# Cross-attention and experts: queries of chunks 2 to 7 from an x that is loaded with features on partitions

**Trace summary.** One profiled execution on the slowest core, in us unless ns is written; L12 is line 12 of the kernel. 1 busy time (PEld: TensorE's weight loads), 2 busy tenths in 40 slices (PEclk: granted clock), 3 DMA queues, 4 the chain that ended last, 5 costly groups with the idle time before them and its releaser, 6 DMA issues.

```text
span 168.1 us, 4409 instructions
## 1 busy us (share of the span) xinstructions
PE 161.1 (96%) x1694; PEld 135.1 (80%) x1694; DVE 129.6 (77%) x382; ACT 123.5 (73%) x257; POOL 73.2 (44%) x123
## 2 busy tenths in 40 slices
PE   7999989999999999999999999999999999996991
PEld 5887759878898798797987868779868986984890
DVE  0869969979798798786956988989878952993552
ACT  3285889977989789989997997779578966805800
POOL 2353591784563862835844064507340640204000
PEclk9999999999999999999999999999999999999999
DMA  5999440020010200000000000000030030003003
GB/s 180 361 333 377 151 125 4 2 66 0 25 43 4 62 0 4 0 4 6 0 0 4 6 0 0 0 4 0 19 108 4 0 125 0 0 4 125 0 0 125
DMA packets 7219, 9.54 MB, mean 57 GB/s; under 512 B 672, under 2 KB 5152, under 8 KB 7200
## 3 DMA queue, kind: packets, MB, share of 16 engines
q1 hardware_dynamic: 6704, 8.69, 15.4%
q10 hardware_dynamic: 496, 0.59, 1.0%
HBM read 7.18 MB, written 2.10 MB: 55 GB/s over the span
## 4 chain that ended last, share of the span: by engine, by line
PE 93%; DVE 3%; ACT 2%; issue 0%
PE bank L284 47%; PE bank_s L284 24%; PE bank L538 13%; PE bank L294 3%; DVE p_sb L883 2%; PE bank L462 2%; PE bank L525 1%; PE bank L528 1%; ACT e_sb L689 1%; PE bank L481 1%; PE bank_s L538 1%; PE bank L488 1%; DVE y_sb L1054 0%; DVE y_sb L1059 0%; ACT g_sb L777 0%; ACT hs_ct L773 0%
## 5 line engine op out<-in xcount | busy, mean ns | idle before, releaser
L883 DVE TENSOR_SCALAR p_sb<-e_sb,e_cap 128x512 f32<-128x512 f32 x32 | 20.4, 663 | 4.4 <-ACT e_sb L689 4.1
L689 ACT ACTIVATE e_sb<-bank_s 128x512 f32<-128x512 f32 x32 | 17.5, 603 | 2.8 <-PE bank_s L284 2.6
L284 PE MATMUL bank_s<-qbd,kt_sb 64*128 64x128 f32 x256 | 18.6, 285 | 0.2 <-ACT e_sb L689 0.2
L284 PEld LDWEIGHTS bank_s<-qbd,kt_sb 64*128 64x128 f32 x256 | 15.5, 187 | 3.3 <-issue 2.1
L661 ACT ACTIVATE kt_sb<-bank,bk_par,const_sb 128x256 f32<-128x256 f32 x30 | 14.8, 603 | 4.0 <-PE bank L284 4.0
L649 ACT ACTIVATE qbd<-bank,bq_place,const_sb 128x256 f32<-128x256 f32 x30 | 14.5, 564 | 3.7 <-PE bank L284 3.6
L284 PE MATMUL bank<-wo_sb,ctxn 128*128 128x256 f32 x64 | 15.8, 390 | 0.0
L777 ACT ACTIVATE g_sb<-bank_s,const_sb 128x512 f32<-128x512 f32 x16 | 10.9, 686 | 6.4 <-PE bank_s L284 6.3
L538 PE MATMUL bank<-wup_hi,gc_hi 128*128 128x256 f32 x60 | 15.0, 289 | 0.0
L538 PE MATMUL bank<-wup_lo,gc_hi 128*128 128x256 f32 x60 | 14.7, 280 | 0.0
L1065 DVE TENSOR_TENSOR g_sb<-g_sb,bank 128x512 f32<-128x512 f32 x10 | 6.5, 685 | 9.5 <-PE bank_s L284 5.0
(11 more groups left out here) (176 smaller groups left out, 470.1 us busy)
## 6 DMA issues: line engine op xcount, KB each, us to landing
ctx_sb<-in_ctx_t SPq DMA_DIRECT2D x8, 256.0 KB, 2.8
out_y<-y_sb SPq DMA_DIRECT2D x7, 256.0 KB, 2.2
x_sb<-in_x SPq DMA_DIRECT2D x1, 1024.0 KB, 5.8
x_sb<-in_x SPq DMA_DIRECT2D x1, 512.0 KB, 6.9
wdn_sb<-in_wdn SPq DMA_DIRECT2D x1, 512.0 KB, 6.2
wup_sb<-in_wup SPq DMA_DIRECT2D x1, 512.0 KB, 7.0
bgb_sb<-in_rows_bgb SPq DMA_DIRECT2D x1, 384.0 KB, 6.0
x_sb<-in_x ACTq DMA_DIRECT2D x1, 256.0 KB, 3.6
```

Source lines behind the costliest of these rows:

```text
L284: return nc.tensor.matmul(o, w, m, start=first, stop=last)
L689: nc.scalar.activation(e_sb[:, b % 2, :].rearrange("p (h r q) -> p r h q", h=KT, r=2), src[:, b % 2], ACT.Exp, scale=SCORE_SCALE).then_inc ...
L883: V.tensor_scalar(p_sb[:, b, :, :, :].rearrange("p h j s -> p (h j s)"), e_sb[:, b % 2, :], e_cap[:, bass.ds(c * BPC + b, 1)], E_LO, ALU.m ...
```

**Old kernel.**

- median of three runs: 170.62 us
- the profiled execution's own time: 169.97 us
- span of the profile: 168.1 us
- PE busy: 161.1 us (96%)
- PEld busy: 135.1 us (80%)
- DVE busy: 129.6 us (77%)
- ACT busy: 123.5 us (73%)
- POOL busy: 73.2 us (44%)
- share of PE in the chain that ended last: 93%
- load of 256 KB of context, issue to landing: 2.8 us

**Task.**

```python
# x: 32 x 64 x 256, ctx: 32 x 64 x 256, all float32
def layer(x, ctx, mask, ...):
    h = (x - mean(x)) / sqrt(var(x) + 1e-5)            # over the 256 features
    q, k, v = h @ Wq.T + bq, ctx @ Wk.T + bk, ctx @ Wv.T + bv   # 16 heads of 16
    p = softmax(clip(where(mask, q @ k.T / 4, -1e4), -50, 50))
    d = clip(rs, 0, 0.3) * ((p @ v) @ Wo.T + bo)
    x = x + layernorm(d) * gamma + beta
    h2 = (x - mean(x)) / sqrt(var(x) + 1e-5)
    # 8 experts of 256 -> 64 -> 256 with exact gelu, the best two of each token weighted, and a shared one
    w = top2_softmax(h2 @ gate.T)
    return x + sum_e w_e * (gelu(h2 @ wd_e.T + bd_e) @ wu_e.T + bu_e) + gelu(h2 @ ws_d.T + bs_d) @ ws_u.T + bs_u
```

**Change tried.** For chunks 2 to 7 x is also loaded with features on partitions (`x_t`, laid out on the host from x). The rows of 1/std are written to memory and read back, broadcast over the partitions. GpSimd multiplies the loaded x by them, ScalarE rounds the product and VectorE subtracts for the rest. The mean is taken out through the weights: two matmuls of TensorE form minus the mean over input features of the query weights, which VectorE adds to them before it splits them. The normalised h and its transposes go for chunks 2 to 7. The rounding of the context of chunks 3 to 7 moves from VectorE to ScalarE; GpSimd waits for the four capped blocks of chunk 0 before its first subtraction; the split of the shared up weights moves from chunk 1 to chunk 6, and the down and up weights are loaded later. In the last group of the experts the broadcast of the combine weights stands behind down(2), and ScalarE takes the parts behind gelu(0).

```diff
+        xt_sb = (h_sb[:, :, :].rearrange("p t d -> p (t d)").rearrange("p (k t) -> p k t", k=KT), ht_sb[:, :, :])
+        rstd_rows = nc.dram_tensor("rstd_rows", ((NCH - 2) * CH,), f32).ap()
+        mean_of = sb("mean_of", [P, 1])
...
+        r_sb = g_sb[:, :, :].rearrange("p m t -> p (m t)")[:, 0:(NCH - 2) * CH]
...
+            def load_xt(c):
+                nc.sync.dma_start(xt_sb[c % 2], x_t[c - 2]).then_inc(xt_in[c % 2], 16)
+
+            def write_rstd(c, end):
+                nc.sync.dma_start(rstd_rows[(c - 2) * CH:(end - 2) * CH].rearrange("(n p) -> p n", p=P),
+                                  rstd1[:, c * TPC:end * TPC],
+                                  allow_slow_non_contiguous=True).then_inc(r_out, 16)
+
+            def read_rstd(c, end):
+                of = slice((c - 2) * CH, (end - 2) * CH)
+                nc.sync.dma_start(r_sb[:, of], rstd_rows[of].unsqueeze(0)
+                                  .broadcast_to([P, (end - c) * CH])).then_inc(r_in, 16)
...
+            nc.sync.dma_start(w5_sb[:, :, :], w5).then_inc(w5_in, 16)
+            for dst, src in ((wsg_sb[:, :, :], wsg), (sel_f[:, :], sel_d)):
                 nc.sync.dma_start(dst, src).then_inc(ffn_w_in, 16)
 
-            for c in range(3, NCH):
-                if c == 3:
-                    sp.wait_ge(v_psum, 2)
-                else:
-                    sp.wait_ge(ctx_lo_ready, c - 3)
-                load_ctx(c)
+            sp.wait_ge(t_psum, 2)
+            load_xt(2)
+            sp.wait_ge(p_pw1, 3)
+            write_rstd(2, 4)
+            sp.wait_ge(q_psum, 1)
+            load_xt(3)
+            sp.wait_ge(r_out, 16)
+            read_rstd(2, 4)
+            sp.wait_ge(v_psum, 2)
+            load_ctx(3)
+            for dst, src in ((wdn_sb[:, :, :], wdn), (wup_sb[:, :, :], wup)):
+                nc.sync.dma_start(dst, src).then_inc(ffn_w_in, 16)
+            sp.wait_ge(ctx_lo_ready, 1)
+            load_ctx(4)
+            sp.wait_ge(ht_lo_ready, 1)
+            load_xt(4)
...
                     values(c + 1)
+                    if c == 0:
+                        mean_of_queries()
                 else:
                     shared_and_gates(0)
                 weigh(c, 2)
                 weigh(c, 3)
                 denominators(c)
-                if c + 2 < NCH:
-                    transpose_h(c + 2)
-                elif not nxt:
+                if not nxt:
                     logits_to_tokens(0)
+
+            def mean_of_queries():
+                pe.wait_ge(mean_set, 1)
+                for k in range(KT):
+                    done = matmul(b_t[:, 0:H], mean_of[:, :].broadcast_to([P, P]), wq_sb[:, k, :],
+                                  k == 0, k == KT - 1)
+                done.then_inc(wq_mean, 1)
...
                     transpose_h2(2 * g + 3)
                     if g:
                         combine_to_rows(g)
-                else:
-                    broadcast_combine(g)
                 down(g, 2)
                 if g == 0:
                     combine_to_rows(g)
+                elif not nxt:
+                    broadcast_combine(g)
                 down(g, 3)
                 if nxt:
...
+            def round_ht(c):
+                act.wait_ge(xs_ready, c - 1)
+                nc.scalar.activation(ht_hi[:, :, :], xt_sb[c % 2], ACT.Copy).then_inc(ht_hi_ready, 1)
+
+            def round_ctx(c):
+                act.wait_ge(ctx_in[c % 2], 16 * (c // 2 + 1))
+                act.wait_ge(v_psum, c - 1)
+                nc.scalar.activation(ctx_hi[:, c % 2, :, :], ctx_sb[:, c % 2, :, :],
+                                     ACT.Copy).then_inc(ctx_hi_ready, 1)
...
                 if 0 < c < NCH - 2:
-                    normalise(c + 2)
+                    round_ctx(c + 2)
                 elif c == NCH - 2:
                     normalise2(0)
                     normalise2(1)
-                if c == 0:
-                    normalise(2)
-                elif nxt:
...
                 gelu(g, 0)
+                if not nxt:
+                    take_parts(g)
                 gelu(g, 1)
                 if nxt:
                     take_h2t(2 * g + 2)
@@ -793,14 +858,12 @@
                     if g:
                         take_rows(g)
                         take_parts(g)
-                else:
-                    take_parts(g)
-                    round_weighed(g, 0)
                 gelu(g, 2)
                 if g == 0:
                     take_rows(g)
                     take_parts(g)
                 if not nxt:
+                    round_weighed(g, 0)
                     round_weighed(g, 1)
                 gelu(g, 3)
                 if nxt:
...
             def rest_of_ht(c):
                 dve.wait_ge(ht_hi_ready, c - 1)
-                V.tensor_tensor(ht_lo[:, :, :].rearrange("p k t -> p (k t)"), b_t[:, :],
-                                ht_hi[:, :, :].rearrange("p k t -> p (k t)").bitcast(f32),
+                V.tensor_tensor(ht_lo[:, :, :], xt_sb[c % 2], ht_hi[:, :, :].bitcast(f32),
                                 ALU.subtract).then_inc(ht_lo_ready, 1)
...
+            def centre_queries():
+                dve.wait_ge(wq_mean, 1)
+                V.tensor_tensor(wq_sb[:, :, :], wq_sb[:, :, :],
+                                b_t[:, 0:H].unsqueeze(1).broadcast_to([P, KT, H]),
+                                ALU.add).then_inc(wq_centred, 1)
+                dve.wait_ge(wq_centred, 1)
...
-                    round_projection(wq_hi, wq_sb)
                     rest_of_projection(1, wk_hi, wk_lo, wk_sb)
-                    rest_of_projection(2, wq_hi, wq_lo, wq_sb)
                     bias_of_out()
...
-                if 0 < c < NCH - 2:
-                    round_ctx(c + 2)
+                if c == 0:
+                    centre_queries()
+                    round_projection(wq_hi, wq_sb)
+                    rest_of_projection(3, wq_hi, wq_lo, wq_sb)
...
+            def scale_xt(c):
+                pool.wait_ge(xt_in[c % 2], 16 * (c // 2))
+                pool.wait_ge(r_in, 16 * (1 + (c > 3) + (c > 6)))
+                G.tensor_tensor(xt_sb[c % 2], xt_sb[c % 2],
+                                r_sb[:, (c - 2) * CH:(c - 1) * CH].unsqueeze(1).broadcast_to([P, KT, CH]),
+                                ALU.mult).then_inc(xs_ready, 1)
+                pool.wait_ge(xs_ready, c - 1)
...
                     coef_x(2)
+                    pool.wait_ge(p_ready, BPC)
                     rest_of_ctx(2)
+                    scale_xt(2)
                     rest_of_projection(1, wv_hi, wv_lo, wv_sb)
                 elif c < NCH - 1:
                     add_beta(c - 1)
-                if c == 1:
-                    pool.wait_ge(ffn_w_in, 16 * 5)
-                    split_shared_up()
...
                     weights_rest(5, 3, wup_hi[:, 2:4, :], wup_lo[:, 2:4, :], wup_sb[:, 2:4, :])
+                if 0 < c < NCH - 2:
+                    scale_xt(c + 2)
                 for n in STATS_IN.get(c, ()):
...
+    d["x_t"] = d["x"].reshape(NCH, CH, KT, P).transpose(0, 3, 2, 1)[2:]
```

More of the change, by code:

```diff
@@ L41, with xattn_moe @@
 C_N = C_RS + 1
-def xattn_moe(nc, x, ctx_t, mask_t, wq, wk, wv, wo, rows_bgb,
+def xattn_moe(nc, x, x_t, ctx_t, mask_t, wq, wk, wv, wo, rows_bgb,
               wdn, wsg, wup, w5, ident_d, sel_d, out):
@@ L169, in b_t2 @@
             return b_gt if c % 2 else b_sg if c else b_t
+        xt_in, xs_ready = (sem("xt_in_a"), sem("xt_in_b")), sem("xs_ready")
+        r_out, r_in, wq_mean, wq_centred, mean_set = (sem("r_out"), sem("r_in"), sem("wq_mean"),
+                                                      sem("wq_centred"), sem("mean_set"))
+        w5_in = sem("w5_in")
         x0_in, x1_in, x23_in, xr_in = sem("x0_in"), sem("x1_in"), sem("x23_in"), sem("xr_in")
@@ L258, in _ @@
             nc.sync.dma_start(xs[:, 4 * TPC:], xv[:, 4 * TPC:]).then_inc(xr_in, 16)
-            for dst, src in ((wdn_sb[:, :, :], wdn), (wsg_sb[:, :, :], wsg), (wup_sb[:, :, :], wup),
-                             (w5_sb[:, :, :], w5), (sel_f[:, :], sel_d)):
+            nc.sync.dma_start(w5_sb[:, :, :], w5).then_inc(w5_in, 16)
+            for dst, src in ((wsg_sb[:, :, :], wsg), (sel_f[:, :], sel_d)):
                 nc.sync.dma_start(dst, src).then_inc(ffn_w_in, 16)
-            for c in range(3, NCH):
-                if c == 3:
-                    sp.wait_ge(v_psum, 2)
-                else:
-                    sp.wait_ge(ctx_lo_ready, c - 3)
-                load_ctx(c)
+            sp.wait_ge(t_psum, 2)
[14 more added lines that the diff above has]
+            load_xt(4)
+            sp.wait_ge(p_pw1, 5)
+            write_rstd(4, 7)
+            sp.wait_ge(ctx_lo_ready, 2)
+            load_ctx(5)
+            sp.wait_ge(r_out, 16 * 2)
+            read_rstd(4, 7)
+            sp.wait_ge(ht_lo_ready, 2)
+            load_xt(5)
+            sp.wait_ge(ctx_lo_ready, 3)
+            load_ctx(6)
+            sp.wait_ge(ht_lo_ready, 3)
+            load_xt(6)
```

(65 more changed lines are left out.)

**Outcome.** The kernel now needs 9.7% more time.

The changed kernel takes 187.32 us (median of 4 runs, 186.08 to 187.46) against 170.53 us: 1.097 times the kernel before, 95% interval 1.091 to 1.102. The time forecast was 166.7 us.

A forecast was written before the change was run, and what follows sets the result against it. TensorE, busy 96% of the span, was taken to bound the kernel. Terms -3.5 - 1.4 - 0.65 + 1.0 = -4.6 us, less 0.7 us for a stall, took 170.53 to 166.7 us, range 165.2 to 168.9.

The forecast's parts named there:

- the first trip of 1/std through memory: Before chunk 2's queries: write and broadcast read, about 2.8 us each, end at 23 to 24; 0.7 us stall allowed.
- The forecast's way to the other side: Slow single-element writes and shared queue delay loads; TensorE stalls some 6 us in chunks 1 to 3; 172 us; slower 0.06.
- Transposes gone, 3.5 us: Four transposes per chunk leave TensorE, 0.58 us net, six times: 3.5 us off the end nearly one for one.
- the claim that only the first trip was tight and that ScalarE and VectorE got lighter: Later trips of 1/std have a chunk and more of slack; ScalarE and VectorE get lighter; no stall priced there.
- The last group, 1.4 us: Last expert group: broadcast behind down(2), parts behind gelu(0) fill TensorE's 1.48 us wait on ScalarE; 1.4 us gained.
- the mean of the query weights: Added TensorE matmuls, of the same shape as the bias matmuls: about 1.0 us of cost.
- a wait of 0.65 us: Chunk 0: GpSimd's wait keeps its work off the caps, ending TensorE's 0.65 us idle before the weighing matmuls.

**Why the prediction was wrong.**

**Main cause: the write of 1/std in single elements, missed in size by a factor of four.** The step that failed first is the price of the first trip of 1/std through memory. The forecast gave the write of 1/std and the read back about 2.8 us each, the landing time of a 256 KB load, and 0.7 us of stall. The write of 512 single 4-byte elements took 11.2 us from its issue at 16.87 to the issue of the read that waits for it, at 28.09; the read took 5.2 us. TensorE stood for 10.2 us before the queries of chunk 2 (36.90 in place of 26.55). With the write laid out as one run of 8 to 24 bytes per partition, all waits kept, the write took 3.0 us, the stall 0.9 us, and the kernel 174.05 us in place of 187.32: 13.3 of the 16.8 us that the change costs. With the writes left out and rows of the same size read from elsewhere it took 173.98 us, no less than with short runs. A bulk load's landing time was the wrong row for a transfer of another shape; the kernel before writes no single elements to memory, so it had no row for it.

The Trainium skill (DMA: Bandwidth & Descriptors, Specifications) puts 512 B as the smallest transfer for full rate, with read-modify-write below. Both layouts are below it and took 11.2 and 3.0 us, so here that threshold tells that such a write is suspect, not what it costs. The same page (Anatomy of one DMA — SWDGE (gpsimd) path) puts most of a fixed cost of about 2 us, for transfers issued by GpSimd, on the confirmation from the target memory. SyncE issued the writes here. The 3.0, 2.8 and 2.9 us of the writes in short runs are of that order, the 8.9 to 11.4 us of those in single elements are not.

**What hung on it was not in the forecast.** After the hole the granted clock was 0.50, the lower of TensorE's two levels (1.2 GHz), from 36.9 to 42 us. The queries took 39.76 - 36.90 = 2.86 us there and 29.15 - 27.57 = 1.58 us in the kernel with short runs; with the scores and the weighing behind them the low clock costs about 2.6 us. And in chunk 2 ScalarE stood for 6.1 us while the second elementwise write was under way, which cost TensorE 2.5 us; behind that wait the clock was 0.53 from 57 to 60 us, and the work from the scores to the next values took 60.53 - 55.64 = 4.89 us against 44.63 - 41.31 = 3.32 with short runs. When that write was put into the kernel without writes and nothing waited for it, the chunk behind it took 14.3 in place of 11.6 us; ScalarE had a gap of 4.9 us, of which 2.2 us are not explained by its operands, and the read behind the write landed after 12.8 in place of 4.9 us. So these writes also cost through what goes on beside them. The forecast's way to the other side had named slow elementwise writes and late loads behind them, but priced the outcome at 172 us, and gave any slowdown 6%.

**Transposes gone, 3.5 us: right on TensorE, wrong at the end.** The forecast took 0.58 us per chunk as a gain one for one. The six sets did go. But they stood just where VectorE divides and then subtracts for the rest of h. In the kernel before, the transposes, the rest and the queries stood like this:

```profile
57.13 0.66 PE L294 MATMUL bank<-const_sb,h_sb 128*128 128x128 f32 x4
59.59 0.69 DVE L863 TENSOR_TENSOR ht_lo<-bank,ht_hi 128x512 fp32r<-128x512 f32 x1
60.42 0.36 PE L284 MATMUL bank<-ht_hi,wq_hi 128*128 128x256 f32 x1
```

The rest was done at 60.3, just before TensorE got to its queries at 60.42. Without the transposes TensorE got there earlier and waited: 0.65 us in the last chunks of the changed kernel, 0.7 to 2.3 us in the kernel with short runs. The period of a chunk was 11.5 us in the late chunks (91.25 - 79.79), before it was 11.2 us (82.94 - 71.71). With rounding and rest one place earlier the kernel with short runs fell from 174.05 to 170.72 us. So the second step that failed is the claim that only the first trip was tight and that ScalarE and VectorE got lighter. VectorE did not: it was busy for 129.6 us before, 134.0 in the changed kernel and 137.3 with both repairs; ScalarE went from 123.5 to 120.3 us.

**Behind the first trip, the operand that now comes from GpSimd through SBUF was counted as free, and it wasn't.** VectorE's subtraction for the rest was 0.68 us long with its operand in PSUM. From SBUF it took 0.66 us where GpSimd was idle when it began, and up to 1.63 us where GpSimd was already at an addition: in the kernel with short runs the one at 63.68 ran 1.63 us against an addition from 63.50 to 64.76. The Trainium skill (SBUF — State Buffer, SBUF: two separate sides) says that a GpSimd instruction that reads SBUF and a VectorE instruction with two SBUF inputs exclude each other at a shared port pair. These durations agree with it. How much of the 2.9 us for which TensorE then waits for the caps comes from this was not measured.

**The last group, 1.4 us: right in its mechanism, and too low.** The reordering of the experts' last group, alone on the kernel before, gave 168.62 in place of 170.63 us, 2.0 us. It is the only part of the change that is shown to gain.

**Chunk 0: the mean of the query weights against a wait of 0.65 us, about right.** The wait before the weighing went (no such wait is in the list of the changed kernel), and the mean took 1.03 us; the scores of chunk 0 start at 13.01 us before and at 13.41 after, those of chunk 1 at 23.92 us in both, so chunk 0 is 0.4 us shorter, transposes included. The sum forecast for it, 1.0 - 0.65 - 0.58, was 0.2 us shorter. That the changed kernel starts its first scores 0.4 us later was not forecast, and why is open.

In sum: 16.8 us lost, 13.3 of them by writing single elements; 3.3 more come back with the rounding and the rest one place earlier; what is left is at 170.72 us, in which the last group's order should count for some 2 us of gain, as it did alone. So the attention part of the change, with both repairs, by this difference still costs about 2 us, and which of the remaining waits (0.9 us at the first queries, 2.9 for caps, 0.8 for exponentials) could be had back stays open. In the experiments with short runs the values come back in another order, so a layout that is both short-run and usable wasn't tried.

**What to carry to other kernels.**

Price a transfer by a row of its own shape. Writes of 256 to 768 single elements from 128 partitions to memory took 9 to 11 us, and held up what ran beside them; short runs took 3 us. When work is taken off the engine that bounds the kernel, look at which chain of another engine ended just behind that work: its slack was the work itself, and that chain has to be moved earlier in the same change. Test such parts one by one: here one part gained 2.0 us by itself, inside a change that lost 16.8.

**What the runs showed of the hardware that I had not expected.**

- The time of the elementwise write is not in the packets that the profile shows, and hardly grows with the number of elements. Three writes of 512, 768 and 256 elements held their waiters for 11.2 us (16.87 to 28.09), 11.4 us (44.22 to 55.58) and 8.9 us (73.4 to 82.25). The packets of the second, 768 elements issued at 44.22, had moved long before its waiter was released at 55.58. The transfers in the window from 44 to 48 us:

```profile
DMA packets 800, 0.04 MB, mean 9 GB/s; under 512 B 784, under 2 KB 784, under 8 KB 800
```

- Bulk loads behind it are held up too. The 256 KB of x issued at 17.9 us landed after 11.5 us, and after 3.5 us behind the short runs; the context load issued behind the second write took 12.0 us. Why the writes act so was not separated: each partition's values as single writes, or several partitions' values in one small stretch of memory.
- ScalarE stood for 6.1 and 4.9 us during two such writes, 5.8 and 2.2 us of it with its operands there; what it waited for is open. Loads of instructions are one candidate, since one that began at 23.6 us, during the first write, took some 5.1 us: its row for the window from 22 to 24 us shows 16.1% of the time of 16 transfer engines, where another one, at 4.2% of the window from 55.6 to 57 us, took 0.9 us. But the trace has no such load within the gap itself.

```profile
q8 instruction: 1, 0.02, 16.1%
```

- The same wait can leave TensorE's clock as it is or halve it. Behind a wait of 2.32 us the granted clock was 0.50 from 66.0 to 68.5 us in the kernel without writes, and 1.00 over the same stretch, behind a wait of the same 2.32 us, in the kernel with short runs. The times of the latter follow its mean clock, 173.20 us at 1.00 and 174.53 and 174.62 us at 0.99. So a wait on TensorE can cost more than its length. Not every lower clock is shown to come from such waits: the kernel before has no wait of TensorE over 1.5 us, and some of its runs show 0.995.
